# A sort's one-hots of places: from a VectorE comparison and a GpSimd product to one VectorE instruction a tile, with the places turned earlier

**Profiler page.** One profiled execution on the slowest core, in us unless ns is written; L12 is line 12 of the kernel. 1 busy time (PEld: TensorE's weight loads), 2 busy tenths in 40 slices (PEclk: granted clock), 3 DMA queues, 4 the chain that ended last, 5 costly groups with the idle time before them and its releaser, 6 DMA issues.

```text
span 3319.2 us, 40589 instructions
## 1 busy us (share of the span) xinstructions
PE 2471.1 (74%) x10683; PEld 1787.1 (54%) x10683; DVE 2008.5 (61%) x4131; ACT 1723.6 (52%) x3710; POOL 2035.2 (61%) x1829
## 2 busy tenths in 40 slices
PE   8899877777677777777999966777777777777640
PEld 4587765565555655655444445555555555555430
DVE  9767456555555555554111227777777777777787
ACT  4456554546555555552333336656666665666620
POOL 0166577777777777774000057777777777777721
PEclk8799898999999999998999967877878877787875
DMA  4200044334346333335444354444444444444413
GB/s 126 73 1 1 24 138 100 111 100 103 92 127 187 115 101 100 100 100 109 175 181 175 157 160 136 128 131 135 132 132 137 132 130 135 129 131 136 130 55 115
DMA packets 177880, 388.51 MB, mean 117 GB/s; under 512 B 42654, under 2 KB 106852, under 8 KB 171027
## 3 DMA queue, kind: packets, MB, share of 16 engines
q0 software_dynamic: 83888, 233.09, 25.8%
q1 hardware_dynamic: 86594, 99.05, 10.3%
q10 hardware_dynamic: 7200, 54.07, 4.0%
HBM read 302.96 MB, written 83.12 MB: 116 GB/s over the span
## 4 chain that ended last, share of the span: by engine, by line
PE 38%; POOL 24%; issue 15%; DMA 12%; DVE 10%; DVEq 2%; POOLq 0%; ACT 0%; SPq 0%; PEldq 0%; ACTq 0%
POOL region L1119 13%; PE ps L1544 10%; PE ps L1494 9%; POOL region L1157 8%; PE ps L1598 8%; DMA region<-y_d,edge_z 7%; DMA region<-ha_d,idx_t 5%; PE ps L1459 4%; DVE nodes L744 4%; DVE region L733 3%; PE ps L1408 2%; PE ps L1583 1%; POOL region L1107 1%; POOL edge_z L1107 1%; DVEq L764 1%
## 5 line engine op out<-in xcount | busy, mean ns | idle before, releaser
L1157 POOL DMA_INDIRECT region<-ha_d,idx_t x880 | 965.3, 1097 | 345.9 <-issue 240.5
L1494 PE MATMUL ps<-region 128*128 128x256 f32 x3424 | 839.6, 403 | 307.6 <-DMA region<-y_d,edge_z 295.2
L1119 POOL DMA_INDIRECT region<-y_d,edge_z x856 | 867.6, 1014 | 273.2 <-issue 220.7
L1494 PEld LDWEIGHTS ps<-region 128*128 128x128 f32 x3424 | 670.6, 201 | 475.3 <-DMA region<-y_d,edge_z 355.7
L633 DVE TENSOR_TENSOR nodes<-ps,nodes 128x512 f32 x856 | 592.0, 692 | 522.7 <-PE ps L1494 417.3
L1598 PE MATMUL ps<-region 128*128 128x264 f32 x1760 | 619.8, 485 | 100.2 <-DVE region L733 62.1
L1268 ACT ACTIVATE region<-iota_n,edge_z 128x256 f32<-128x256 f32 x856 | 364.6, 496 | 466.8 <-PE ps L1494 465.1
L1598 PEld LDWEIGHTS ps<-region 128*128 128x128 f32 x1760 | 359.5, 229 | 284.8 <-DVE nodes L744 128.7
L744 DVE TENSOR_TENSOR nodes<-ps,nodes 128x264 f32 x880 | 373.3, 424 | 9.6 <-PE ps L1598 3.1
L1544 PE MATMUL ps<-region,edge_z 128*128 128x512 f32 x800 | 353.5, 595 | 0.0
L1583 PEld LDWEIGHTS ps<-edge_z,region 128*128 128x128 f32 x1760 | 253.9, 216 | 74.5 <-issue 62.9
(11 more groups left out here) (219 smaller groups left out, 2687.7 us busy)
## 6 DMA issues: line engine op xcount, KB each, us to landing
ha_d<-region ACTq DMA_DIRECT2D x50, 1056.0 KB, 4.0
region<-near_d SPq DMA_DIRECT2D x55, 512.0 KB, 3.9
region<-ha_d,idx_t POOLq DMA_INDIRECT x880, 2.9
region<-y_d,edge_z POOLq DMA_INDIRECT x856, 2.8
edge_z<-level_d SPq DMA_DIRECT2D x55, 136.0 KB, 3.3
kl_d<-region SPq DMA_DIRECT2D x8, 903.0 KB, 16.6
edge_z<-kl_d SPq DMA_DIRECT2D x55, 129.0 KB, 2.1
y_d<-edge_z SPq DMA_DIRECT2D x25, 256.0 KB, 3.2
```

The costliest lines, as they stand in the source:

```text
L1119: g.indirect_dma_start(rows0[c % RING][:, u, :], None, y_d, bass.IndirectOffsetOnAxis(ap=y_idx[:, k:k + 1], axis=0), bounds_check=node_bou ...
L1157: g.indirect_dma_start(rows[s][:, k, :], None, ha_rows, bass.IndirectOffsetOnAxis(ap=idx_t[:, B * b + k:B * b + k + 1], axis=0), bounds_ch ...
L1494: mm = t.matmul(ps[:, u, h * D:(h + 1) * D], lhsT=sel0[c % 4][:, u, h * P:(h + 1) * P], rhs=rows0[c % RING][:, u, :], start=True, stop=True)
```

**Old kernel.**

- median of 3 executions: 3336.82 us (3332.13 to 3357.59)
- the profiled execution: 3321.11 us, its span 3319.2 us
- granted TensorE clock over the span: 0.867
- busy over the span: PE 2471.1, DVE 2008.5, ACT 1723.6, POOL 2035.2 us
- 148.3 to 168.3 us (the first two moves): PE busy 20.00 us, granted clock 0.50
- 168.3 to 392.5 us (the other moves): PE busy 210.17, DVE 150.98, ACT 119.86, POOL 141.42 us, granted clock 0.93
- waits of PE and PEld for GpSimd's product (L1107): PE 28.6 us, PEld 39.8 us before it (the two overlap in time)
- places, DVE L485 x30: 94.3 us, 3.1 us each (1.94 to 5.01)
- product, POOL L1107 x30: 159.7 us, 6.10 us median
- DVE L673, 128x256, two pointer operands, x50: 0.41 us each

**Reference program.**

```python
edge_index = jnp.stack([src, dst])
# _L0_gnn_ref
w0_features, w1_features = x @ w0, x @ w1
dst, src = (edge_index[0], edge_index[1])
neighbours = jax.ops.segment_sum(w1_features[src], dst, num_segments=x.shape[0])
x = _layernorm(x + jax.nn.relu(w0_features + neighbours))
# _L1_gnn_ref: relational attention over the same edges
h_all = jnp.einsum('nf,rof->rno', x, W).reshape(r, n, h, d)
...
out = jax.ops.segment_sum(h_src * w[..., None], dst, num_segments=n)
x = _layernorm(x + out.reshape(n, h * d))
```

**Patch.** Each batch's 128x1792 comparison on VectorE and product on GpSimd become 28 VectorE instructions of 128x64 that compare the place with the iota and multiply by the value, with both as per-partition pointer operands (the place converted to float once). The transposition of the ranks, its copies and the split stand behind tile 41 of y and no longer behind the last one, 49; two smaller insertions (`WIDE_AT`, `WAB_AT`) move four tiles forward. The core of the diff:

```diff
-    WIDE_AT, WAB_AT = 20, 28
+    WIDE_AT, WAB_AT, TURN_AT = 16, 24, 41
...
         q_i = view(region, 9 * KR, KR).bitcast(I32)
+        p_f = view(region, 9 * KR, KR)
...
@@ VectorE
             v.tensor_scalar(w_i, q_i, 6, None, ALU.logical_shift_right).then_inc(wp_made, 1)
             v.tensor_scalar(p_i, q_i, HC - 1, None, ALU.bitwise_and).then_inc(wp_made, 1)
             v.wait_ge(wp_made, 2)
+            do(v.tensor_copy(p_f, p_i))
             v.wait_ge(sort_in, IN["v"])
...
             def places_of(k):
                 if k >= 3:
                     v.wait_ge(moved, k - 2)
-                tiles = slice(TB * k, TB * k + TB)
-                v.tensor_tensor(at[k % 3], iota_row[:, 0:HC].unsqueeze(1).to_broadcast([P, TB, HC]),
-                                p_i[:, tiles].unsqueeze(2).to_broadcast([P, TB, HC]), ALU.is_equal).then_inc(at_made, 1)
+                for j in range(TB):
+                    tile = slice(TB * k + j, TB * k + j + 1)
+                    last = v.tensor_scalar(at[k % 3][:, j, :], iota_row[:, 0:HC], p_f[:, tile], v_col[:, tile],
+                                           ALU.is_equal, ALU.mult)
+                last.then_inc(at_filled, 1)
...
@@ GpSimd
-            g.wait_ge(sort_in, IN["v"])
-            for k in range(NBT):
-                g.wait_ge(at_made, k + 1)
-                g.tensor_tensor(at[k % 3], at[k % 3], v_col[:, TB * k:TB * k + TB].unsqueeze(2).to_broadcast([P, TB, HC]),
-                                ALU.mult).then_inc(at_filled, 1)
-
...
@@ ScalarE, in the loop over the tiles of y
-
-            a.wait_ge(sort_ps, PS["q"])
-            for n, blocks in enumerate((slice(0, 4), slice(4, BLK))):
-                a.copy(by_blocks(q_i)[:, blocks, :],
-                       ps[:, 6 + n, 0:(blocks.stop - blocks.start) * P].rearrange("p (b t) -> p b t", t=P)).then_inc(sort_in, 1)
+                if tile == TURN_AT:
+                    a.wait_ge(sort_ps, PS["q"])
+                    for n, blocks in enumerate((slice(0, 4), slice(4, BLK))):
+                        a.copy(by_blocks(q_i)[:, blocks, :],
+                               ps[:, 6 + n, 0:(blocks.stop - blocks.start) * P].rearrange("p (b t) -> p b t", t=P)).then_inc(sort_in, 1)
...
@@ TensorE, in the loop over the tiles of y
-
-            t.wait_ge(summed, BK + 1)
-            t.wait_ge(sort_in, IN["wab"])
-            turn_rows(q_row, 6).then_inc(sort_ps, 1)
+                if tile == TURN_AT:
+                    t.wait_ge(summed, BK + 1)
+                    t.wait_ge(sort_in, IN["wab"])
+                    turn_rows(q_row, 6).then_inc(sort_ps, 1)
```

More of the change, by code:

```diff
@@ L283, in graph_layers @@
         names = """pads_set edges_in acol_in w_in iotas setup sort_ps sort_in y_ps y_done y_kept bt_made masked counted v_made
-            wd_made cells_made scans summed wp_made at_made at_filled win_v win_a moved halves_made s_near s_made
+            wd_made cells_made scans summed wp_made at_filled win_v win_a moved halves_made s_near s_made
             o_ps y_ready segs0 sel0_near sel0_made added0 pool_turns rows_stored firsts_made step_rows steps_stored
@@ L292, in graph_layers @@
         (pads_set, edges_in, acol_in, w_in, iotas, setup, sort_ps, sort_in, y_ps, y_done, y_kept, bt_made, masked,
-         counted, v_made, wd_made, cells_made, scans, summed, wp_made, at_made, at_filled, win_v, win_a, moved,
+         counted, v_made, wd_made, cells_made, scans, summed, wp_made, at_filled, win_v, win_a, moved,
          halves_made, s_near, s_made, o_ps, y_ready, segs0, sel0_near, sel0_made, added0, pool_turns, rows_stored,
```

**Estimate beforehand.** A loop over two batches through VectorE, GpSimd and TensorE, about 15 us, was taken to bound the sort's moves. GpSimd's product out of it (16 us) and an earlier start (2 us) made 18 us less: 3319 us, between 3300 and 3344.

**Outcome.** Change in run time: +0.9%.

| | before | after |
|---|---|---|
| median, 27 executions each | 3330.93 us (3312.52 to 3357.59) | 3361.98 us (3347.78 to 3376.77) |
| ratio | | 1.009, 95% interval 1.0072 to 1.0107 |
| the profiled execution, its span | 3321.11, 3319.2 us | 3364.13, 3362.2 us |
| first move starts | 148.27 us | 148.08 us |
| last settle ends | 392.4 us | 433.1 us |

The kernel became 0.9% slower, 31 us by the medians. The two traces differ by 43 us, 41 of them between the first move and the last settle: 244 us became 285. What follows the stage is unchanged within 3 us.

A forecast was written before the change was run, and what follows sets the result against it.

The forecast's parts named there:

- the cost of a small instruction: Places on VectorE: a 64-column instruction takes about 0.13 us (0.05 fixed), some 3.8 us a batch for 28.
- TensorE's clock: Sort's moves: TensorE already busy for 210 of the 224 us from 168 to 392, at granted clock 0.93.
- the removal of GpSimd's product from the loop: Loop over two batches in the sort's moves: 6.1 us leave it, 224 to 208 us, 16 us less.
- The earlier transposition of the ranks: Ahead of the first move: ScalarE's windows start only 1 to 2 us earlier; 2 us in the sum.
- The rival: Places on VectorE: starts every 0.22 us, 8.9 us of VectorE a batch, 267 us for 30 batches, about 3360 us.
- a change within 1%: Whole kernel: time within 1% of before, chance 0.80; faster by over 1% 0.12, slower by over 1% 0.08.

**Why the prediction was wrong.**

The forecast was 3319 us and a gain of 18; measured was 3362 us and a loss of 31. In the traces the loss lies in one stage, from the first move to the last settle of the sort: 244 us before, 285 after. A move is a batch's 56 matmuls of the one-hots of windows with those of places, and VectorE makes the places of 28 edge tiles for each; a settle then puts its result in its columns, by four matmuls.

**The step that failed: the cost of a small instruction.** The forecast held that one 64-column VectorE instruction with two pointer operands starts 0.13 us after the one before it, so that a batch's 28 take 3.8 us. They take 6.3 us. The forecast had a good row (256 columns with two pointers, 0.33 us from start to start) but split those 0.33 us by a slope from another kind of instruction: a 2940-column comparison of two tensors, at 1.09 ns a column. One with a single tensor input runs at 0.53 ns a column, so the 256 columns were 0.14 us of the 0.33 and not 0.28, and the part that doesn't shrink with the columns was 0.19 us and not 0.05. Blocks of such instructions, measured by themselves, show 0.223 us for 64 columns and 0.198 for 16; each of the two pointer operands is 0.060 us of that. The trace before held rows with the right slope: with one tensor input 428 columns took 0.38 us and 896 took 0.63, which is 0.52 ns a column, while 896 columns with two took 1.09 us. It also held a row of small ones, with 17 columns and one pointer operand:

```profile
905.57 1.20 DVE L600 TENSOR_SCALAR pick<-iota_row,region 128x17 f32<-128x17 f32 x8
```

The last one's 0.23 us taken off, these start every 0.139 us ((1.20 - 0.23) / 7), where 0.05 us and 17 columns at 1.09 ns would give 0.07.

The Trainium skill, "VectorE: DVE Perf Modes", section "The perf-mode tier table", puts fp32 `tensor_scalar` at twice the rate of fp32 `tensor_tensor`; the 0.53 against 1.09 ns a column agree. The Trainium skill, "Vector Engine (DVE) Microarchitecture Reference", section "Measured stream behaviour on trn2", gives about 75 ns per instruction after queue overlap; the block without pointer operands agrees (0.102 us less 64 columns at 0.53 ns is 0.068 us), and those with two do not (0.189 us), so a sum by that figure alone would have missed as well.

**The main cause of the measured outcome.** VectorE's work for a batch's places grew from a comparison of 2.0 us when undisturbed (3.1 on average beside GpSimd) to 6.3 us, and with the windows and the spreading of a move's result over two halves, which are VectorE's too, it needs 9.6 us in three batches of four, against 6.64 us of TensorE at full clock. In the stage VectorE is busy for 245 of 285 us, where the whole stage had taken 244. That the cause is the time on VectorE, and nothing else in the change, two runs show. With the same places made by two long VectorE instructions (4.0 us a batch), GpSimd still idle and the transposition of the ranks still early, the stage took 212 us and the kernel 3285.91 us, 1.3% under before (32 of these 39 us are the stage; the rest lies behind it, without a cause shown). With these two padded to 6.5 us by a repeated comparison, the stage took 288 us and the kernel 3365.43 us, 1.1% over before.

**The clock took the rest.** The forecast left TensorE's clock as it was. It fell from 0.93 to 0.77 over the moves behind the first two: in four stretches, 105 us in all, TensorE ran at 0.51 to 0.52 (the 1.2 GHz level) and needed 12.8 us a batch, more than VectorE. In these VectorE was idle for 16 us (105.1 us less 89.3 busy). As an estimate, those 16 us are what the lower clock added, and the other 25 of the stage's 41 us (285 less 16 is 269, against 244) are the slower places. Each of the four follows directly on an idle gap of TensorE of 2.5 to 2.7 us, in which it waited for places; the gaps of the kernel before were of 0.4 and 1.2 us, and three of its ten longer ones were followed by a low stretch, of 11 us each. Padding two long instructions brought gaps of up to 3.0 us and such low stretches again (clock 0.76), and places made in 4.0 us left no gap and no such stretch (0.99). So the falls came with the waits for places, and the slow places are the cause of both. The Trainium skill, "TensorE: Matmul & The Clock Gate", section "What's actually happening", says that activity is what releases the throttle. The 192 us without a gap at 0.99 agree; but unbroken work didn't raise the clock at once here: the first two moves, 20.00 us without a gap, ran at 0.50, and the longest of the four stretches was busy for 35.47 of 35.50 us at 0.51. Which gap sets off a fall, and what ends a low stretch, wasn't isolated.

**The gain was sized too low as well.** The forecast took 16 us for the removal of GpSimd's product from the loop, on the ground that TensorE was already busy for 210 of 224 us. With places made by two long instructions nothing held TensorE, and its same matmuls took 192 us in place of 210. Most of that is the clock: the 34 us before at 0.59 would take some 20 at 0.99, as an estimate, which is 14 of the 18 us. The stage lost 32 us. Busy time at a granted clock of 0.93 wasn't a floor.

**The earlier transposition of the ranks** was expected to be worth 1 to 2 us, and is worth nothing that was measured. Alone, with the comparison and the product left as they were, it gave 3328.32 us against 3325.01, ratio 1.0017 (0.9981 to 1.0052), with the first move at 148.97 us against 148.27. ScalarE makes the windows of batch 0 (10.5 us) behind its last copies of y, and the transposition only moved ahead of those.

**The rival was the better account.** The forecast's strongest way to the other side, starts every 0.22 us, 8.9 us of VectorE a batch and 3360 us, names the mechanism. That its time came within 2 us is partly luck: it had the stage at 267 us where 285 were measured, as it left the clock alone too, and it counted from 3337 us, the median of three executions, where 27 gave 3331. The forecast gave 0.80 to a change within 1%, and the loss of 0.9% falls in there, but by luck as well: a small gain was expected, by a sum with the wrong cost in it. The forecast preferred 0.13 to 0.22 us on a split of one row that the rows above would have checked.

**What to carry to other kernels.**

Price a small instruction from rows of its own kind at two widths, and count its pointer operands: a split of one duration by a slope of another kind of instruction can be off by a factor of four in the fixed part, which is most of the cost at 64 columns (0.19 of 0.22 us). Folding two elementwise passes into many small instructions pays only if their starts together stay under the passes they replace; here two passes of 1792 columns (4.0 us) beat 28 fused instructions of 64 columns (6.3 us). And before work goes from a helper engine to the next busiest, add up what that engine would then need per turn of the loop and compare it with the bounding engine, with both outcomes of the doubtful term.

**What the runs showed of the hardware that was not expected.**

- A pointer operand of a VectorE `tensor_scalar` costs 0.060 us from start to start each (0.102, 0.163 and 0.223 us with none, one and two at 64 columns).
- In the form used here the row's mean duration (0.301 us) is not the rate: instructions start every 0.223 us, and the merged row of a block shows it.
- The comparison of 1792 columns took 2.0 us with GpSimd idle, and up to 4.3 us in the moves behind the first two while GpSimd made its product (3.1 us on average); with the product on VectorE too, both together took 4.0 us.
- TensorE's granted clock stayed at 0.99 over 192 us without a gap, and was 0.76 to 0.77 over the moves behind the first two where gaps of 2.5 to 3.0 us stood between some of them. In the kernel after it then stayed low through 10 to 36 us of unbroken work.
- GpSimd's product took 6.10 us in 22 of the 30 batches, but 3.19 us in the other 8. The 22 are those in which VectorE's comparison for the windows had started just before it:

```profile
229.39 3.21 DVE L491 TENSOR_TENSOR region<-iota_row,edge_z 128x2940 f32<-128x2940 f32 x1
229.55 6.10 POOL L1107 TENSOR_TENSOR region<-region,edge_z 128x1792 f32<-128x1792 f32 x1 [1.96 <-DVE region L485]
233.28 4.25 DVE L485 TENSOR_TENSOR edge_z<-iota_row,edge_z 128x1792 f32<-128x1792 f32 x1
237.61 3.19 POOL L1107 TENSOR_TENSOR edge_z<-edge_z 128x1792 f32<-128x1792 f32 x1 [1.96 <-DVE edge_z L485]
```

So the one that started second grew by about the time that both ran (2.9 us on GpSimd here, and 2.2 us on VectorE's comparison at 233.28), while the first kept its time. Some half of the 6.1 us that the forecast counted as GpSimd's is time beside VectorE's windows. Another order of the two on VectorE was not tried.
